# Band attention of a two-layer network: scratch in the layout of the stack, maxima sent before loads, short memsets, masks by selection

## The chip, the core and the metric

The kernel runs on one core of one Trainium2 chip. The metric is the device time of one execution in microseconds; three executions of the kernel before are shown below. TensorE (PE) multiplies matrices into PSUM, VectorE (DVE), ScalarE (ACT) and GpSimd (POOL) work element by element, and SyncE (SP) issues the DMA transfers. Each engine runs its own queue in order and waits on semaphores.

## What is computed

Two layers with a modulated residual each: a Mamba block and a mixture of experts, then an attention over 16 heads of 8 elements and two layers of local attention. The change touches only the attention of the second layer. Its mask, with 4 sequences of 1024 tokens, is

```
blk = i // BLOCK == j // BLOCK          # BLOCK = 32
glob = (i < N_GLOBAL) | (j < N_GLOBAL)  # N_GLOBAL = 4
slide = jnp.abs(i - j) <= WINDOW        # WINDOW = 128
mask = (blk | glob | slide) & (j <= i)
```

so a tile of 128 queries sees its own key block below the diagonal, the key block before it above the diagonal, and the first four keys of the sequence. Softmax with the row maximum subtracted, then the product with the values, follow.

## The kernel before

One stage follows another, with a barrier between them. Three of them matter here.

**Layer norm 3** (`layernorm`, lines 165 to 245): 8 tiles of 512 tokens go PE, ACT, PE, ACT, DVE. Line 237 multiplies, line 239 scales and shifts a tile with one DVE instruction. Beside it GpSimd clears buffers of the next stages (`clear_stacks`, lines 2170 to 2173): `zeros`, all of the key stack `kst` with ones and all of the query stack `qx` with zeros, one memset each. Before this stage a block issues five weight loads on SP (line 2184).

**Rope** (`rope_qkv`, 932 to 1052): 8 tiles of 512 tokens. PE makes queries, keys and their turned partners; DVE multiplies by the tables (line 1017), GpSimd adds the pairs (1034), ACT rounds the sum to a high part `hi` (999), DVE forms the rest `lo` (line 75, called from 1010). SP writes both parts to a DRAM scratch `qk_scratch` (1045, 1046), four transfers a tile. `hi` and `lo` have two buffers: a tile waits until the transfers of the tile two before it have landed (997, 1009). After tile 2, SP issues the first loads of the stacks: the keys of sequence 0 and three chunks of queries (`load_first`, 2165).

**Band attention** (`band_attention`, 1055 to 1390): 32 query tiles g, eight per sequence. The stacks hold, per group of 4 heads, 32 rows: two rows for the negated row maxima (high and low part), then 8 rows each of high, low and high part of the queries against high, high and low part of the keys; the keys have ones in the first two rows. One product of a query stack with a key stack so gives score minus maximum. In step t the queues hold:

- PE, per quarter s of the step: the plain scores of tile t+2 (1178), the scores minus maxima of tile t with queries along the free axis (1190 to 1196; for the key block before, line 1190 first adds the mask by a product), the transposition of the maxima of tile t+1 (1227, in s = 0), the products with the values of the quarter before (1212, 1215), in s = 0 those of tile t-1 with the product for the first four keys.
- DVE: 16 masked row maxima of tile t+2 (1329), in s = 1 the normalisation of tile t-1, in s = 3 preparations for tile t+3 (1338, 1341), and at the end the two parts of the maxima (1348, 1355).
- ACT: the exponentials (1311) and the copy of the transposed maxima to `mT` (1292).
- GpSimd: a selection (1163) that zeroes the masked half of the diagonal block after the exponential.
- SP: at even t first the next chunk of queries (16 transfers, each head group three of 8 rows and one of zeros, lines 912 to 920), at t = 8 and 16 the keys of the next sequence (12 transfers, 923 to 929), and only then the maxima of tile t+1 (8 transfers of one row each, 1147 to 1150). The keys of sequence 1 come at the start of the stage (1135).

The product of 1195 for tile t+1 waits for its maxima (line 1194), so PE's whole queue does.

Of the kernel before, what the change touches and what calls it, by code (L numbers as in the profile page):

```python
# [24 lines left out]
P = 128  # L25
# [881 lines left out]
RING_Q = 3  # L907
MASKED = -1e30
# [3 lines left out]
def load_queries(sp, parts, zeros, qx, n, q_in):  # L912

    for G in range(4):
        for r, z in enumerate((0, 1, 0)):
            sp.dma_start(qx[32 * G + 2 + 8 * r:32 * G + 10 + 8 * r, n % RING_Q, 4 * G:4 * G + 4, :],
                         parts[z, 32 * G:32 * G + 32, n * CHUNK:(n + 1) * CHUNK].rearrange("(e d) n -> d e n", d=DH)
                         ).then_inc(q_in[n % RING_Q], 16)
        sp.dma_start(qx[32 * G:32 * G + 2, n % RING_Q, 4 * G:4 * G + 4, :],
                     zeros[:, :].rearrange("z (e n) -> z e n", e=4)).then_inc(q_in[n % RING_Q], 16)  # L920


def load_keys(sp, parts, kst, b, k_in):

    for G in range(4):
        for r, z in enumerate((0, 0, 1)):
            sp.dma_start(kst[32 * G + 2 + 8 * r:32 * G + 10 + 8 * r, b % 2, :, :],
                         parts[2 + z, 32 * G:32 * G + 32, b * L:(b + 1) * L].rearrange("(e d) n -> d e n", d=DH)
                         ).then_inc(k_in[b % 2], 16)


def rope_qkv(nc, tag, h, qkv_w, rope, qs, k_first, v, vgc, blk, parts, load_first):
# [3 lines left out]
    with PhaseMemory(nc, tag) as m:  # L936
# [18 lines left out]
        g_done = m.sem("g_done")  # L955
        written = [m.sem(f"written{j}") for j in range(2)]
# [7 lines left out]
        with nc.Block() as block:  # L964
# [22 lines left out]
            def _(act):  # L987
                for t in range(NT):
# [5 lines left out]
                    for r in range(2):  # L994
                        act.wait_ge(sum_done, 2 * t + r + 1)
                        if t >= 2:
                            act.wait_ge(written[t % 2], 64 * (t // 2))
                            act.wait_ge(lo_done, 2 * (t - 2) + r + 1)
# [5 lines left out]
            def _(dve):  # L1004
                def halves(t):
                    for r in range(2):
                        dve.wait_ge(hi_done, 2 * t + r + 1)
                        if t >= 2:
                            dve.wait_ge(written[t % 2], 64 * (t // 2))
# [17 lines left out]
            def _(pool):  # L1027
                for t in range(NT):
# [1355 lines left out]
```

## Time and profile before

| | us |
|---|---|
| three executions | 2803.05, 2805.67, 2807.09 |
| their median | 2805.67 |
| the profiled execution | 2794.42 |
| its span, first to last instruction | 2792.3 |

The profile comes from one execution of its own, which took 11.25 us less than the median of the three; 2.1 us of it lie outside the span. Busy times below are those of instructions that the profiler recorded. A row of a timeline shows when an instruction or a merged run of them started, how long it took, on which engine and line, what it wrote and read, and in brackets how long the engine had been idle before it and what ended that.

### The profile page before, as it was taken

How to read it: one execution, taken by the hardware profiler on the slowest of the kernel's cores; microseconds unless marked ns; L12 is line 12 of the kernel's file. 1: busy time of each engine (PE TensorE's matmuls, PEld its weight loads, DVE VectorE, ACT ScalarE, POOL GpSimd, SP SyncE). 2: the span in 40 equal slices, each digit the busy share in tenths (PEclk: the TensorE clock that was granted, in tenths of full speed). 3: DMA queues.
4: the chain of work that ended last, by engine and by line, in shares of the span. 5: the costliest groups of instructions: out<-in, count | busy, mean ns of one | idle time of the engine just before them, and what ended most of it. 6: DMA issues, size and time to landing. Idle time of an engine off the chain costs nothing. (4 is left out here: it accounts for less than half of the span.)

```text
span 2792.3 us, 44683 instructions
## 1 busy us (share of the span) xinstructions
PE 2259.8 (81%) x12108; PEld 1443.1 (52%) x12108; DVE 2020.6 (72%) x5078; ACT 1293.4 (46%) x2291; POOL 895.7 (32%) x631
## 2 busy tenths in 40 slices
PE   7968788779999866977994878888876788888877
PEld 3322222357777524655671656565632566565633
DVE  4658888678888756766765878787834878787844
ACT  4244453446666522433342635454544535354544
POOL 0069999310000232211220615253300516152500
PEclk9879999879999986998997999999998889999989
DMA  1023222122120123011001000000000000000000
GB/s 55 2 92 109 102 90 90 61 63 61 31 61 31 44 86 106 25 36 44 22 10 64 1 1 0 0 0 0 0 23 8 1 1 0 0 0 0 0 1 30
DMA packets 39481, 94.54 MB, mean 34 GB/s; under 512 B 5560, under 2 KB 14032, under 8 KB 38416
## 3 DMA queue, kind: packets, MB, share of 16 engines
q1 hardware_dynamic: 39312, 92.59, 10.3%
q8 instruction: 69, 1.13, 0.2%
q14 instruction: 100, 0.82, 0.1%
HBM read 80.64 MB, written 10.88 MB: 33 GB/s over the span
## 5 line engine op out<-in xcount | busy, mean ns | idle before, releaser
L572 DVE TENSOR_TENSOR_SCAN ms_st<-ms_ring,ms_inp 128x1024 f32<-128x1024 f32 x128 | 289.5, 2284 | 47.8 <-POOL ms_inp L539 35.9
L607 PE MATMUL ms_p_y<-ms_st,k_consts 128*128 128x512 f32 x512 | 258.9, 633 | 76.6 <-DVE ms_st L572 76.4
L539 POOL TENSOR_TENSOR ms_inp<-ms_w,ms_Bb 128x1024 f32<-128x1024 f32 x128 | 296.5, 2377 | 7.4 <-DVE ms_st L572 7.4
L1671 ACT ACTIVATE at_ss<-at_ms,at_nmx 128x128 f32<-128x128 f32 x512 | 169.1, 391 | 223.1 <-DVE at_nmx L1779 223.1
L1847 POOL TENSOR_TENSOR at_oT<-at_oT 128x512 f32<-128x512 f32 x128 | 164.7, 1286 | 335.5 <-DVE at_oT L1717 335.4
L1311 ACT ACTIVATE ba_pT<-ba_p_t 128x512 f32<-128x512 f32 x240 | 131.7, 595 | 234.5 <-PE ba_p_t L1195 234.5
L835 ACT ACTIVATE mo_hid<-mo_p_up,b_gw 128x512 f32<-128x512 f32 x256 | 169.3, 691 | 131.6 <-PE mo_p_up L82 130.8
L1833 POOL TENSOR_TENSOR at_lns<-at_q,d_dc 128x512 f32<-128x512 f32 x128 | 136.5, 1069 | 261.2 <-PE at_bank L1562 258.6
L82 PE MATMUL at_bank<-at_sh_hi,d_qk_w_hi 128*128 128x512 f32 x256 | 143.2, 559 | 94.4 <-DVE at_sh_lo L75 83.8
L1329 DVE CUSTOM_DVE_ANT_0 ba_dump<-ba_p_s,c_cm,ba_gmin 128x256 f32<-128x256 f32 x384 | 163.4, 480 | 77.1 <-PE ba_p_s L1178 74.4
L607 PEld LDWEIGHTS ms_p_y<-ms_st,k_consts 128*128 128x128 f32 x512 | 91.2, 195 | 243.7 <-DVE ms_st L572 170.8
L506 ACT ACTIVATE ms_ring<-a_delta 128x1024 f32<-128x1024 f32 x128 | 131.5, 1028 | 182.9 <-DVE ms_st L572 173.8
L1717 DVE SCALAR_TENSOR_TENSOR at_oT<-at_bank,d_dv,d_tables 128x512 f32<-128x512 f32 x256 | 179.0, 738 | 26.1 <-PE at_bank L82 26.0
L1562 PE MATMUL at_bank<-at_k,at_lns 128*128 (+1 forms) x1024 | 159.6, 306 | 42.3 <-DVE at_v_mid L1741 22.6
L75 DVE TENSOR_TENSOR mo_hid_lo<-mo_hid,mo_hid_hi 128x512 fp32r<-128x512 f32 x256 | 173.5, 692 | 15.5 <-ACT mo_hid_hi L839 10.0
L1163 POOL TENSOR_SCALAR_AFFINE_SELECT ba_pT<-ba_pT 128x512 f32<-128x512 f32 x128 | 81.2, 634 | 303.2 <-ACT ba_pT L1311 303.2
L1562 PEld LDWEIGHTS at_bank<-at_k,at_lns 128*128 128x128 f32 x1024 | 138.0, 210 | 66.7 <-issue 60.0
L1779 DVE CUSTOM_DVE_ANT_0 at_ms<-at_bank,d_masks 128x128 f32<-128x128 f32 x512 | 135.1, 290 | 38.1 <-PE at_bank L1562 19.8
L1766 DVE TENSOR_TENSOR at_rn<-at_bank,at_rs 64x128 f32<-64x128 f32 x512 | 147.9, 289 | 15.0 <-PE at_bank L1587 3.7
L1178 PE MATMUL ba_p_s<-c_kst,c_qx 128*128 128x256 f32 (+1 forms) x512 | 120.2, 324 | 22.6 <-DVE ba_mask_r L70 17.2
L1556 PE MATMUL at_bank<-at_sq,d_dc 128*128 128x512 f32 x256 | 131.9, 597 | 8.1 <-DVE at_ss L1726 8.1
L1644 ACT ACTIVATE at_sq<-at_bank 128x512 f32<-128x512 f32 x128 | 75.0, 586 | 128.5 <-PE at_bank L82 127.7
(243 smaller groups left out, 5390.3 us busy)
## 6 DMA issues: line engine op xcount, KB each, us to landing
ms_Bb<-B_scratch SPq DMA_DIRECT2D x16, 2048.0 KB
mo_wb<-w_scratch SPq DMA_DIRECT2D x8, 2048.0 KB
c_kst<-qk_scratch SPq DMA_DIRECT2D x48, 128.0 KB
c_qx<-qk_scratch SPq DMA_DIRECT2D x192, 32.0 KB
bw_w_full<-in_W SPq DMA_DIRECT2D x2, 2048.0 KB
qk_scratch<-rq_hi SPq DMA_DIRECT2D x16, 256.0 KB
qk_scratch<-rq_lo SPq DMA_DIRECT2D x16, 256.0 KB
c_qx<-ba_mT SPq DMA_DIRECT2D x256, 2.0 KB
```

Source lines behind the costliest of these rows:

```text
L75: return engine.tensor_tensor(lo.bitcast(F32R), full, hi, ALU.subtract)
L82: last = nc.tensor.matmul(out, w[i].bitcast(F32R), x[j].bitcast(F32R), start=start and n == 0, stop=stop and n == 2)
L539: nc.gpsimd.tensor_tensor(inp[:, at % NI, :], w[:, c, :], Bb[:, q % 2, i, :], ALU.mult).then_inc(inp_done, 1)
L572: nc.vector.tensor_tensor_scan(st[:, at % NT, :], ring[place(b, k) % ND][:, :], inp[:, at % NI, :], 0.0, ALU.mult, ALU.add).then_inc(st_do ...
L607: last = nc.tensor.matmul(p_y[:, c, a, :], ident, st[:, at % NT, a * TILE:(a + 1) * TILE], start=False, stop=n == NS - 1)
L835: nc.scalar.activation(hid[:, i, :], p_up[:, i, :], ACT.Gelu_apprx_tanh, bias=bias).then_inc(gelu_done, 1)
L1329: nc.vector.tensor_tensor_reduce(dump[:, u % 2, 0:width], p_s[:, G // 2, G % 2 * W2:G % 2 * W2 + width], mask_s[:, 1 if g % NI8 == 1 else ...
L1562: nc.tensor.matmul(bank[e][:, r * KW:(r + 1) * KW], qm[:, 4 * e + r, :], k[:, r, bass.ds(i * QT + QT - WIN + e * WIN, KW)], start=True, st ...
L1671: nc.scalar.activation(pr[:, s, :], ms[:, s % 4, :], ACT.Exp, bias=nmx[:, s:s + 1], scale=-1.0).then_inc(exp_done, 1)
L1717: last = nc.vector.scalar_tensor_tensor(out=turned[:, n % 2, a, :], in0=bank[2 * a + n % 2][:, :], scalar=W["scales"][:, 2 * z + a:2 * z + ...
L1766: last = nc.vector.tensor_tensor(on[e * WIN:(e + 1) * WIN, 4 * a:4 * a + 4, :].rearrange("q (r z) d -> q r z d", z=2)[:, :, z, :], o[rows, ...
L1847: nc.gpsimd.tensor_tensor(tsum[:, n % 4, :], turned[:, n % 2, 0, :], turned[:, n % 2, 1, :], ALU.add).then_inc(sum_done, 1)
```

## The change

Scratch and loads: the scratch gets the layout of the stack, `[2, 16 heads, 26 rows, T]`, so that a load of queries or keys is 4 transfers of 26 rows. The two rows of zeros (queries) and ones (keys) are written into the scratch once, from a new input `fill`. Rope writes six transfers a tile, `hi` twice. The first loads are split: after tile 2 the keys of sequence 0 and the first chunk of queries, after tile 4 the other two chunks.

Maxima: in a step the maxima of the next tile are issued before the loads of the step, as 4 transfers of two rows. The keys of sequence 1 are loaded at t = 0.

Memsets: layer norm 3 keeps eight memsets of a quarter of one slot each; twelve more stand in GpSimd's queue of the rope stage, two after each of the tiles 0 to 5. `zeros` is gone.

Masks: the block before is masked by a selection after the exponential, as the diagonal block is, except in the second tile of a sequence, which keeps the product. The product with the values then waits for the selection.

```diff
 def load_queries(sp, parts, qx, n, q_in):
     for G in range(4):
-        for r, z in enumerate((0, 1, 0)):
-            sp.dma_start(qx[32 * G + 2 + 8 * r:32 * G + 10 + 8 * r, n % RING_Q, 4 * G:4 * G + 4, :],
-                         parts[z, 32 * G:32 * G + 32, n * CHUNK:(n + 1) * CHUNK].rearrange("(e d) n -> d e n", d=DH)
-                         ).then_inc(q_in[n % RING_Q], 16)
-        sp.dma_start(qx[32 * G:32 * G + 2, n % RING_Q, 4 * G:4 * G + 4, :],
-                     zeros[:, :].rearrange("z (e n) -> z e n", e=4)).then_inc(q_in[n % RING_Q], 16)
+        sp.dma_start(qx[32 * G:32 * G + ROWS, n % RING_Q, 4 * G:4 * G + 4, :],
+                     parts[0, 4 * G:4 * G + 4, :, n * CHUNK:(n + 1) * CHUNK].rearrange("e r n -> r e n")
+                     ).then_inc(q_in[n % RING_Q], 16)
...
                     if t % 2 == 0:
                         pool.wait_ge(sum_done, 2 * t + 2)
                         nc.gpsimd.tensor_copy(k_first[:, t // 2, :], whole_k[:, t % 2, 0:NG4]).then_inc(first_done, 1)
+                    if t in clears:
+                        clear, n = clears[t]
+                        for e in (0, 1) if t % 2 == 0 else (2, 3):
+                            clear(n, e).then_inc(cleared, 1)
...
-                    for r in range(2):
-                        sp.dma_start(parts[2 * r, :, tile(t)], hi[:, t % 2, r, :]).then_inc(written[t % 2], 16)
-                        sp.dma_start(parts[2 * r + 1, :, tile(t)], lo[:, t % 2, r, :]).then_inc(written[t % 2], 16)
-                    if t == 2:
+                    for r, places in enumerate((((0, hi), (1, lo), (2, hi)), ((0, hi), (1, hi), (2, lo)))):
+                        for place, part in places:
+                            sp.dma_start(parts[r, :, 2 + DH * place:2 + DH * (place + 1), tile(t)], part[:, t % 2, r, :]
+                                         ).then_inc(written[t % 2], 16)
+                    if t in loads:
+                        sp.wait_ge(filled, 32)
                         for j in range(2):
-                            sp.wait_ge(written[j], 64)
-                        load_first(sp)
+                            sp.wait_ge(written[j], 96)
+                        loads[t](sp, cleared)
...
+        def selected(g, a):
+            return a == 1 or g % NI8 > 1
...
-                load_keys(sp, parts, kst, 1, k_in)
                 for t in range(-2, NQ):
-                    if t >= 2 and t % 2 == 0 and t // 2 + 2 < N_CHUNK:
-                        sp.wait_ge(t_done, last_block(t - 1, 3) + 1)
-                        load_queries(sp, parts, zeros, qx, t // 2 + 2, q_in)
...
                     if 0 <= t + 1 < NQ:
                         g = t + 1
                         slot, c0 = queries(g)
                         sp.wait_ge(mc_done, g + 1)
-                        for z in range(2):
-                            for G in range(4):
-                                sp.dma_start(qx[32 * G + z:32 * G + z + 1, slot, 4 * G:4 * G + 4, c0:c0 + QT],
-                                             mT[HB * z + 4 * G:HB * z + 4 * G + 4, g % 2, :]).then_inc(m_in[g % 2], 16)
+                        for G in range(4):
+                            sp.dma_start(qx[32 * G:32 * G + 2, slot, 4 * G:4 * G + 4, c0:c0 + QT],
+                                         mT[8 * G:8 * G + 8, g % 2, :]).then_inc(m_in[g % 2], 16)
+                    if t == 0:
+                        load_keys(sp, parts, kst, 1, k_in)
+                    if t >= 2 and t % 2 == 0 and t // 2 + 2 < N_CHUNK:
+                        sp.wait_ge(t_done, last_block(t - 1, 3) + 1)
+                        load_queries(sp, parts, qx, t // 2 + 2, q_in)
...
-                for g in range(NQ):
-                    for s in range(4):
-                        n = number[(g, s, 1)]
+                for n, (g, s, a) in enumerate(blocks):
+                    if selected(g, a):
+                        side = 1 if a else -1
                         pool.wait_ge(exp_done, n + 1)
...
-                    if a == 0:
-                        nc.tensor.matmul(p_t[:, n % RT, :], mask_r[:, 2, :].bitcast(F32R),
-                                         mask_r[:, 1 if g % NI8 == 1 else 0, :].bitcast(F32R).unsqueeze(1
-                                         ).to_broadcast([P, 4, QT]), start=True, stop=False)
+                    by_mask = not selected(g, a)
+                    if by_mask:
+                        nc.tensor.matmul(p_t[:, n % RT, :], mask_r[:, 1, :].bitcast(F32R),
+                                         mask_r[:, 0, :].bitcast(F32R).unsqueeze(1).to_broadcast([P, 4, QT]),
+                                         start=True, stop=False)
...
-                        if a == 0:
+                        if selected(g, a):
+                            pe.wait_ge(cut_done, cuts[n])
+                        else:
                             pe.wait_ge(exp_done, n + 1)
-                        else:
-                            pe.wait_ge(cut_done, 4 * g + s + 1)
...
+            def clear_first():
+                for e in range(4):
+                    clear_keys(0, e).then_inc(cleared, 1)
+                for e in range(4):
+                    clear_queries(0, e).then_inc(cleared, 1)
+
+            clears = {t: [(clear_queries, 1), (clear_queries, 2), (clear_keys, 1)][t // 2] for t in range(6)}
...
+                        for r in range(2):
+                            sp.dma_start(parts[r, :, 0:2, :], d["fill"][r:r + 1, :, :].to_broadcast([HB, 2, T])
+                                         ).then_inc(filled, 16)
```

## Rows read from the trace of the kernel before

**Rows 1.** Busy time by stretch: us, PE, PEld, DVE, ACT, POOL, clock, DMA, GB/s
```profile
994.00:1072.00 78.00, 41.95 (x136) 22.49 (x136) 38.05 (x52) 14.19 (x28) 24.03 (x20) 0.77 0.44 145
1105.00:1468.00 363.00, 312.03 (x4767) 237.91 (x4755) 245.65 (x1129) 138.46 (x297) 78.03 (x123) 0.95 0.11 27
```

**Rows 2.** What PE waited for, 1080 to 1468 us; us in total, times, longest
```profile
PE ba_p_t L1195 <- DMA c_qx<-ba_mT: 44.8, 13, 14.4
```

**Rows 3.** Timeline, PE; two of those waits; start us, us, engine, line
```profile
1122.79 0.49 PE L1195 MATMUL ba_p_t<-c_qx,c_kst 128*128 128x512 f32 x1 [1.37 <-DMA c_qx<-ba_mT]
...
1202.49 0.80 PE L1195 MATMUL ba_p_t<-c_qx,c_kst 128*128 128x512 f32 x1 [14.22 <-DMA c_qx<-ba_mT]
```

**Rows 4.** Timeline, the SP queue, around the second key load and one later step
```profile
1177.26 0.96 SPq L916 DMA_DIRECT2D c_qx<-qk_scratch  x3
...
1184.31 4.21 SPq L927 DMA_DIRECT2D c_kst<-qk_scratch  x12
1188.57 21.40 SPq L1149 DMA_DIRECT2D c_qx<-ba_mT  x16
...
1306.59 4.88 SPq L1149 DMA_DIRECT2D c_qx<-ba_mT  x8
```

**Rows 5.** Busy time by stretch: key load, scratch writes, after the key load
```profile
1077.00:1086.00 9.00, 5.88 (x21) 4.75 (x21) 7.06 (x38) 0.02 (x1) 3.25 (x5) 0.50 0.51 127
1065.00:1071.00 6.00, 0.00 (x0) 0.00 (x0) 0.47 (x1) 0.00 (x0) 0.00 (x0) 0.59 0.94 350
...
1200.00:1202.00 2.00, 0.00 (x0) 0.00 (x0) 0.00 (x0) 0.00 (x0) 0.00 (x0) 0.50 0.02 4
```

**Rows 6.** Busy time of one undisturbed step
```profile
1431.74:1442.28 10.54, 10.54 (x174) 8.34 (x166) 8.85 (x43) 4.63 (x10) 2.54 (x5) 1.00 0.02 4
```

**Rows 7.** Timeline of that step
```profile
1433.06 1.09 ACT L1311 ACTIVATE ba_pT<-ba_p_t 128x512 f32<-128x512 f32 x2 [1.40 <-PE ba_p_t L1195]
...
1434.21 0.63 POOL L1163 TENSOR_SCALAR_AFFINE_SELECT ba_pT<-ba_pT 128x512 f32<-128x512 f32 x1 [1.85 <-ACT ba_pT L1311]
...
1435.97 0.43 PE L1212 MATMUL ba_p_o<-ba_pT,ba_vpad 128*32 128x128 f32 x8
...
1437.31 0.16 DVE L75 TENSOR_TENSOR ba_m<-ba_nmx,ba_m 128x16 fp32r<-128x16 f32 x1
1437.33 0.40 PE L1190 MATMUL ba_p_t<-ba_mask_r 128*128 128x512 f32 x1
...
1437.57 0.39 PE L1195 MATMUL ba_p_t<-c_qx,c_kst 128*128 128x512 f32 x1
...
1438.26 0.27 PE L1227 MATMUL ba_p_x<-k_consts,ba_m 128*32 128x128 f32 x1
...
1439.11 0.25 ACT L1292 ACTIVATE ba_mT<-ba_p_x 32x128 fp32r<-32x128 f32 x1
...
1440.65 0.48 DVE L1329 CUSTOM_DVE_ANT_0 ba_dump<-ba_p_s,c_cm,ba_gmin 128x256 f32<-128x256 f32 x1 [1.32 <-PE ba_p_s L1178]
```

**Rows 8.** Line 1190: duration ns min/median/max, first and last start
```profile
L1190 PE MATMUL ba_p_t<-ba_mask_r x112: 390/396/628, 1101.6 to 1462.1; 128*128 128x512 f32 x112
```

**Rows 9.** The scaled rows h of layer norms 3 and 4, same columns
```profile
L239 DVE TENSOR_SCALAR ch_h<-ln_xn,k_mod x8: 545/546/10782, 968.5 to 993.1; 128x512 f32<-128x512 f32 x8
L239 DVE TENSOR_SCALAR d_y<-ln_xn,k_mod x8: 545/546/548, 1493.2 to 1506.4; 128x512 f32<-128x512 f32 x8
```

**Rows 10.** Timeline, GpSimd in layer norm 3
```profile
968.63 10.33 POOL L2173 MEMSET c_qx<- 128x12288 f32 x1
```

**Rows 11.** Timeline of the rope stage: GpSimd, SP, ScalarE
```profile
1014.12 1.28 POOL L1034 TENSOR_TENSOR c_qs<-rq_turned 128x512 f32<-128x512 f32 x1 [1.43 <-DVE rq_turned L1017]
...
1019.31 1.27 POOL L1034 TENSOR_TENSOR c_qs<-rq_turned 128x512 f32<-128x512 f32 x1 [2.25 <-DVE rq_turned L1017]
...
1019.61 4.97 SPq L927 DMA_DIRECT2D c_kst<-qk_scratch  x12
...
1051.60 0.63 ACT L999 ACTIVATE rq_hi<-c_qs 128x512 fp32r<-128x512 f32 x1 [27.41 <-issue]
```

More of the change, by code:

```diff
@@ L907, with load_queries, rope_qkv @@
 RING_Q = 3
+ROWS = 2 + 3 * DH
 MASKED = -1e30
 MASKED_R = -float(2 ** 100)
-def load_queries(sp, parts, zeros, qx, n, q_in):
+def load_queries(sp, parts, qx, n, q_in):
     for G in range(4):
-        for r, z in enumerate((0, 1, 0)):
-            sp.dma_start(qx[32 * G + 2 + 8 * r:32 * G + 10 + 8 * r, n % RING_Q, 4 * G:4 * G + 4, :],
-                         parts[z, 32 * G:32 * G + 32, n * CHUNK:(n + 1) * CHUNK].rearrange("(e d) n -> d e n", d=DH)
-                         ).then_inc(q_in[n % RING_Q], 16)
-        sp.dma_start(qx[32 * G:32 * G + 2, n % RING_Q, 4 * G:4 * G + 4, :],
-                     zeros[:, :].rearrange("z (e n) -> z e n", e=4)).then_inc(q_in[n % RING_Q], 16)
+        sp.dma_start(qx[32 * G:32 * G + ROWS, n % RING_Q, 4 * G:4 * G + 4, :],
+                     parts[0, 4 * G:4 * G + 4, :, n * CHUNK:(n + 1) * CHUNK].rearrange("e r n -> r e n")
+                     ).then_inc(q_in[n % RING_Q], 16)
 def load_keys(sp, parts, kst, b, k_in):
     for G in range(4):
[L926 to L932, printed above, removed]
+        sp.dma_start(kst[32 * G:32 * G + ROWS, b % 2, :, :],
+                     parts[1, 4 * G:4 * G + 4, :, b * L:(b + 1) * L].rearrange("e r n -> r e n")).then_inc(k_in[b % 2], 16)
+def rope_qkv(nc, tag, h, qkv_w, rope, qs, k_first, v, vgc, blk, parts, filled, loads, clears):
     NT = T // TILE
@@ L955, in rope_qkv @@
         g_done = m.sem("g_done")
+        cleared = m.sem("cleared")
         written = [m.sem(f"written{j}") for j in range(2)]
@@ L1072, in band_attention @@
         nmx = m.sb("nmx", [P, 2, HB])
-        m32 = m.sb("m32", [P, 2, 2, HB])
+        m32 = m.sb("m32", [P, 2, 4, 2, 4])
         mT = m.sb("mT", [2 * HB, 2, QT])
@@ L1114, in has_global @@
             return g % NI8 > 1
+        def selected(g, a):
+            return a == 1 or g % NI8 > 1
         blocks = [(g, s, a) for g in range(NQ) for s in range(4) for a in (0, 1) if a or has_prev(g)]
         number = {key: n for n, key in enumerate(blocks)}
+        cuts = [sum(selected(g, a) for g, s, a in blocks[:n + 1]) for n in range(len(blocks))]
         globals_before = [sum(has_global(f) for f in range(g)) for g in range(NQ + 1)]
@@ L2162, in build, with clear_queries, clear_keys, load_first @@
             cleared = c.sem("cleared")
+            filled = c.sem("filled")
             blk = cc[0:NH, HB:HB + P]
-            def load_first(sp):
-                load_keys(sp, parts, kst, 0, k_in)
-                for n in range(RING_Q):
-                    load_queries(sp, parts, zeros, qx, n, q_in)
-            def clear_stacks():
-                nc.gpsimd.memset(zeros[:, :], 0.0).then_inc(cleared, 1)
-                nc.gpsimd.memset(kst[:, :, :, :], 1.0).then_inc(cleared, 1)
-                nc.gpsimd.memset(qx[:, :, :, :], 0.0).then_inc(cleared, 1)
+            def clear_queries(n, e):
+                return nc.gpsimd.memset(qx[:, n, 4 * e:4 * e + 4, :], 0.0)
+            def clear_keys(n, e):
+                return nc.gpsimd.memset(kst[:, n, e, :], 0.0)
+            def clear_first():
[4 more added lines that the diff above has]
+            clears = {t: [(clear_queries, 1), (clear_queries, 2), (clear_keys, 1)][t // 2] for t in range(6)}
+            def load_first(sp, done):
+                load_keys(sp, parts, kst, 0, k_in)
+                load_queries(sp, parts, qx, 0, q_in)
+            def load_later(sp, done):
+                sp.wait_ge(done, 8)
+                for n in (1, 2):
+                    load_queries(sp, parts, qx, n, q_in)
             with PhaseMemory(nc, "ch_") as ch:
@@ L2292, in layout @@
     mask_s[:, 1, 0:QT][(jj >= ii) | (jj < NG4)] = 0
-    mask_t = np.full((P, 2, QT), MASKED_R, f)
-    mask_t[:, 0][ii >= jj] = 0
-    mask_t[:, 1][(ii >= jj) | (ii < NG4)] = 0
+    mask_t = np.where((ii >= jj) | (ii < NG4), f(0), f(MASKED_R))
     ones_pad = np.zeros((P, 4, 4, DH), f)
@@ L2349, in layout @@
         "cm": c(cm),
+        "fill": c(np.stack([np.zeros((2, T), f), np.ones((2, T), f)])),
         "out_w1": c(i["L1_attn_out_w"].T),
```

59 lines of the change are left out of this document (30 added, 29 removed).

## The prediction

> **What bounds the kernel now.** I read the stages first. The change touches the stretch from 958 to 1468 us, and two parts of it carry the argument [rows 1]: the rope stage, where PE is busy 42 of 78 us at a mean clock of 0.77 of full speed and nothing else fills the time, and band attention, where PE is busy 312 of 363 us. So in band attention PE is the bound, and the question is what fills the missing 51 us. The list of what PE waited for answers it: 44.8 us in 13 waits are for the maxima that SP sends to the query stack [rows 2]. There are two kinds. Eleven last 1.2 to 2.1 us, one before every second tile; two, at the key loads, last 14.2 and 14.4 us [rows 3].
>
> The SP queue shows why [rows 4]. At t = 8 the query transfers start at 1177.26, the key transfers at 1184.31, and the maxima only at 1188.57: 7.05 us of issuing queries and 4.26 us of issuing keys stand ahead of the maxima. The maxima themselves take 4.88 us for 8 issues, 0.61 each. Behind a key load there is a second queue: the transfers engage half of the DMA engines (share 0.51) at 127 GB/s, while the scratch writes engage nearly all (0.94) at 350 GB/s [rows 5]. The keys of a sequence are 12 x 131 KB = 1.57 MB, 12.4 us at 127 GB/s; the engines have nothing left only by 1200, and PE goes on at 1202.49 [rows 3, 5].
>
> An undisturbed step takes 10.54 us, PE is busy in all of it at full clock, DVE in 8.85 and GpSimd in 2.54 [rows 6].
>
> **The change part by part.**
>
> **Maxima ahead of loads: 48 us.** In a step the copy to mT starts 2.1 us after the old maxima were split (1437.31 to 1439.11, plus 0.25 to the end) [rows 7], some 2.4 us into the step. Four issues at 0.61 are 2.4 us, so all are out at 4.8 us. In the long wait PE went on within 2.5 us of the engines running empty [rows 3, 5]; I take 2 us for landing. The maxima are there at about 7 us of a step of about 10, and the cover is 3 us. The loads move behind them: 8 issues at 0.35 (4.21/12) are 2.8 us, and a chunk is wanted two steps later. After a key load the next maxima stand behind 1.70 + 0.43 MB. They are issued 12.4 us after the step began, the loads 4.8 us after, and they are wanted at 20. At 127 GB/s the loads end at 4.8 + 16.8 = 21.6 and PE waits about 4 us at t = 9 and 17; at 203 GB/s (13 engines at the 15.9 GB/s that one of 8 showed) they end at 15.3 and it doesn't wait. The row with 8 rows a transfer kept 8 engines busy, so I take 26 = 2 x 13 rows to give 13. The Trainium skill, "DMA: Bandwidth & Descriptors", section "Why a DMA increments its semaphore by 16 and not by 1", says that a DMA uses the largest number up to 16 that divides the slowest dimension of both sides; the share of 0.51 agrees with 8. By it the loads get 13 engines and the maxima, two rows from eight, two instead of four, which speaks against this part. So the term is 44.8 us, and some 1.5 us after each of the two long waits, where the first product took 0.80 instead of 0.49 us because the clock had fallen to its 1.2 GHz level [rows 3]: 48 us. Bounds 40 (both key loads keep 4 us) and 50.
>
> **Selection for the block before: 17 us.** Of 112 mask products [rows 8] 16 stay, 96 go, three quarters of the 32 tiles with four each. A product starts 0.24 us before the next [rows 7], so a step loses 0.96 us of PE work, 23 us in 24 steps, if PE remains the bound. It doesn't everywhere. DVE finishes the parts of the maxima at 1437.47, the transposition runs at 1438.26 with its weights some 0.2 us before, so there are 0.5 us of slack; DVE then starts the next quarter at 1440.65 after 1.32 us of waiting, and works without a gap until the next parts [rows 7]. That loop, parts, transposition, values, scores, maxima, parts, takes 10.54 - 0.5 = 10.0 us, and PE alone would take 9.6. In the tiles 2 to 4 of a sequence DVE has its full list and the loop sets 10.0: a gain of 0.5 each. In the tiles 5 to 7 some of the preparations, or the width of the maxima, fall away, and I take 0.96. Four sequences times (1.5 + 2.9) are 17.5. GpSimd gets 96 more selections of 0.63 us, 61 us of its free time; in a step 2.54 becomes 5.1 of 10. The new wait stands on PE ahead of the values, with the scores of the next tiles queued behind it. Two exponentials end at 1433.6 and 1434.15; two selections would end at 1434.3 and 1434.9; the values start at 1435.97, or 0.5 earlier without masks [rows 7]. That leaves 0.5 us, so it costs nothing. Bounds 0 (PE waits for the selection what it saved) and 23.
>
> **Memsets in layer norm 3: 9.6 us.** One scaling took 10.78 us instead of 0.55, beside the query memset of 10.33 us [rows 9, 10]. From the first scaled tile to the last it is 24.6 us here and 13.2 in layer norm 4, which has no memset [rows 9]. Eight pieces of 1024 elements at 10.33/12288 us are 6.9 us and end near 968, when DVE's first scaling is due. The gain is between 10.2 and 11.4, I take 10.5. Two more issues ahead of the stage (line 2184) are 2 x 0.45, judged by the 0.61 and 0.35 of [rows 4], and lie on the path: -0.9.
>
> **Rope: 12 us.** Before, SP issued 60 transfers after tile 2, from 1019.61 on, and ACT stood still for 27.4 us until 1051.60 for its buffers [rows 11]. That goes: 8 issues after tile 2 and 8 after tile 4, 2.8 us each. What is late next is the DMA engines. A tile now writes 6 x 262 KB = 1.57 MB, 4.2 us at 372 GB/s (350/0.94) [rows 5], against a tile time of 5.2 us (1014.12 to 1019.31) [rows 11]. The first loads are 2.13 MB, 10.5 us at 203 GB/s, the later ones 0.85 MB, 4.2 us. On the old clock: writes of tile 2 from 1017.6 to 1022, loads to 1033, tile 3 to 1037, tile 4 to 1041, loads to 1045.5. Tile 5 waits for the buffers of tile 3 until 1038.5 and writes to 1050, tile 6 to 1054, tile 7 to 1058.3. With landing and barrier the stage ends at 1060.5 instead of 1072. Bounds: +18 if the loads run at the rate of the writes, -6 if the six writes of a tile, scattered over 26-row blocks, take 6.5 us. The twelve memsets of 0.86 us go in pairs of 1.7 into gaps of GpSimd of 1.43 and 2.25 us [rows 11]; if they held up DVE as the row of layer norm 3 shows, 6 x 1.7 = 10 us of compute, they would fall into the wait of tile 5, which is as long. The Trainium skill, "SBUF — State Buffer", section "Who interferes with whom", has it that a DVE instruction with two SBUF inputs contends only with a GpSimd instruction that reads SBUF; by that these memsets hold up nothing, and the trace has no row for it.
>
> The smaller mask copy, the two-row `m32` layout and the keys of sequence 1 at t = 0 (wanted six steps later) I cost at nothing: the start of band attention waits for the memsets of `vpad`, which stay.
>
> **Sum.** 48 + 17.5 + 9.6 + 12 = 87 us. The profiled execution took 2794.4 us (span 2792.3 and 2.1 around it), so 2707; the median of the runs lies 11.3 us above it, and I carry that over: 2719.
>
> **The rivals.**
>
> *Writes fill the DMA engines.* The rope stage moves 15.6 MB instead of 11.2, and then loses 6 us instead of gaining 12. For it: the share of 0.94 during the writes; against it: 4.2 is less than 5.2 us. Time 2737.
>
> *The loop between GpSimd and PE takes the mask's gain.* If a selection starts 0.5 us late (GpSimd serves both blocks in order), PE waits and the masks bring nothing: 2736. Against it: GpSimd was idle 1.85 us before its selection.
>
> *Maxima late after all.* Two rows to a transfer may run on half as many engines as one row of four heads did. Behind the keys the old ones took at most 2.5 us [rows 3, 5]; twice that is 5, and they land at 10 us instead of 7. That costs up to 0.5 us in each of 31 steps, and 4 us at each key load stay: 24 us, 2743.
>
> *Slower: the 26 rows are split narrowly.* Every transfer of a stack in the trace has a number of rows that is a power of two. If only powers of two count, 26 rows give 2 engines, 32 GB/s. A sequence needs 1.70 + 4 x 0.43 = 3.4 MB, 106 us against 78 of compute, and the first 2.13 MB hold up the start of band attention by 66 us. Four sequences then take about 425 us of transfers after 1021, and the last tiles follow: the stage ends near 1485 instead of 1468, less the 10 of the layer norm, and with maxima behind every load some 20 us more: 2830. It decides from 3 engines down; from 4 on the kernel is faster than before.
>
> **How the numbers follow.** The forecast of 2719 gets 0.60, the full writes 0.15, the selection 0.11, the late maxima 0.10, the narrow split 0.04. The bounds of the terms sum to 50 + 23 + 10.5 + 18 = 101 at best, and rarely all at once, 2704; the three milder rivals end at 2743. With some 7 us on either side for the spread between chips and of two together the range is 2696 to 2750. A difference of 0.2%, 5.6 us, is about what a measurement of this kernel can tell from none. Faster 0.95, same 0.01, slower 0.04.
>
> **What would show it.** Right: PE's list of waits has no maxima, or under 10 us; steps of tiles 2 to 4 at 10.0 us, 5 to 7 under 9.8; no scaling above 1.5 us in layer norm 3; a share near 0.8 during a key load; ACT's wait in rope under 12 us. Wrong: waits of PE for selections, a share near 0.13 during loads, or the last writes of rope landing later than 65 us after its start.

## The result

| | us |
|---|---|
| before, median of 4 executions | 2804.36 (2794.18 to 2807.09) |
| after, median of 4 executions | 2707.84 (2702.17 to 2713.57) |
| ratio, 95% interval | 0.966 (0.963 to 0.970) |
| span of the profiled execution, before and after | 2792.3, 2711.9 |

The medians differ by 96.5 us, the two profiled spans by 80.4. In the changed stretch, from SP's first issue of it to the first product of the projection, 510.4 us became 424.3: 86.1 less, where 87 were predicted. The other 10 us of the medians' difference are in no trace: the stages that no edit touches vary by more than that from one execution to the next (below). By part, with bounds from the timelines; a step of band attention runs from one normalised tile to the next, and the 2.6 us from the last one to the projection did not change:

| part of the stretch | before | after | gain | predicted |
|---|---|---|---|---|
| SP's first issue to layer norm 3's first product | 2.7 | 4.4 | -1.7 | -0.9 |
| layer norm 3, to the first product of rope | 33.9 | 23.0 | 10.9 | 10.5 |
| rope, to the first memset of band attention | 77.3 | 73.9 | 3.4 | 12 |
| from there to the first scores | 7.2 | 3.7 | 3.5 | 0 |
| first scores to the first normalised tile | 26.2 | 25.8 | 0.4 | 0 |
| 31 steps of band attention | 360.5 | 291.0 | 69.5 | 65.5 |

The same two stretches as in [rows 1], after (us, PE, PEld, DVE, ACT, POOL, clock, DMA, GB/s): PE is now busy in 286 of 293 us, at full clock.

```profile
990.00:1064.00 74.00, 43.36 (x136) 22.82 (x136) 37.61 (x52) 14.09 (x28) 34.12 (x32) 0.80 0.68 211
1094.00:1387.00 293.00, 286.30 (x4641) 217.17 (x4639) 241.88 (x1125) 139.31 (x296) 134.82 (x219) 0.99 0.15 36
```

What PE waited for in band attention (us in total, times, longest). The maxima, 44.8 us in [rows 2], have 0.3 left; the selections cost 0.2.

```profile
PE ba_p_t L1203 <- DMA c_qx<-ba_mT: 0.3, 1, 0.3
PE ba_p_o L1220 <- POOL ba_pT L1170: 0.2, 1, 0.2
```

The SP queue at the second key load, and the eight us after it. Against [rows 4] the maxima stand first, and 8 issues take 3.3 us instead of 28 in 11.3. Against [rows 5] the loads have a share of 0.86 and 176 GB/s instead of 0.51 and 127.

```profile
1158.13 2.57 SPq L1148 DMA_DIRECT2D c_qx<-ba_mT  x4
1160.75 1.68 SPq L916 DMA_DIRECT2D c_qx<-qk_scratch  x4
1162.47 1.65 SPq L924 DMA_DIRECT2D c_kst<-qk_scratch  x4
...
1165.00:1173.00 8.00, 8.00 (x123) 6.11 (x123) 7.78 (x37) 4.04 (x9) 2.54 (x4) 1.00 0.86 176
```

One full step, as in [rows 6], takes 9.85 us instead of 10.54. GpSimd is busy in 4.92 of it, as predicted (5.1).

```profile
1346.00:1355.85 9.85, 9.85 (x162) 7.58 (x160) 8.65 (x41) 4.73 (x10) 4.92 (x9) 1.00 0.01 4
```

In layer norm 3 no scaling takes longer than 0.55 us ([rows 9]: 10.78), and the short memsets ([rows 10]: one of 10.33) are over after 7.2 us.

```profile
L239 DVE TENSOR_SCALAR ch_h<-ln_xn,k_mod x8: 545/546/547, 975.5 to 988.7; 128x512 f32<-128x512 f32 x8
...
967.33 3.62 POOL L2178 MEMSET c_kst<- 128x1024 f32 x4 [393.27 <-SPq L188]
970.90 3.63 POOL L2175 MEMSET c_qx<- 128x1024 f32 x4
```

### The profile page after: what moved, and what is told of

It is laid out like the page before. It is cut to its first block and busy times, and to the rows that moved or that the text cites. A ratio compares the mean times of both kernels' runs of the same rounds, so it can differ in the third digit from the quotient of the medians.

```text
span 2711.9 us, 44296 instructions
## 1 busy us (share of the span) xinstructions
PE 2234.9 (82%) x12012; PEld 1421.4 (52%) x12012; DVE 2003.6 (74%) x5078; ACT 1294.4 (48%) x2291; POOL 952.1 (35%) x744
## 5 line engine op out<-in xcount | busy, mean ns | idle before, releaser
L1170 POOL TENSOR_SCALAR_AFFINE_SELECT ba_pT<-ba_pT 128x512 f32<-128x512 f32 x224 | 138.3, 634 | 172.7 <-ACT ba_pT L1319 171.4
L1726 DVE SCALAR_TENSOR_TENSOR at_oT<-at_bank,d_dv,d_tables 128x512 f32<-128x512 f32 x256 | 179.0, 738 | 24.8 <-PE at_bank L82 24.7
L75 DVE TENSOR_TENSOR mo_hid_lo<-mo_hid,mo_hid_hi 128x512 fp32r<-128x512 f32 x256 | 173.5, 692 | 14.8 <-ACT mo_hid_hi L839 9.1
L2178 POOL MEMSET c_kst<- 128x1024 f32 x8 | 7.3, 950 | 393.3 <-SPq L188 393.3
```

What stands on the lines that cost most here:

```text
L75: return engine.tensor_tensor(lo.bitcast(F32R), full, hi, ALU.subtract)
L1726: last = nc.vector.scalar_tensor_tensor(out=turned[:, n % 2, a, :], in0=bank[2 * a + n % 2][:, :], scalar=W["scales"][:, 2 * z + a:2 * z + ...
```

## The experiments

Each kernel was profiled in one execution; the last two were timed in 6 and 5. Each is read in its own stage, as in the table above, since the unchanged stages behind the stretch took 1310 to 1329 us from one profiled execution to the next. The rope stage, where a kernel leaves it as in the changed one, took 72.1 to 74.8 us in four executions, 73.4 on average; differences are taken from that.

### The order on the SP queue

In the changed kernel, loads ahead of the maxima again:

```diff
+                load_keys(sp, parts, kst, 1, k_in)
                 for t in range(-2, NQ):
-                    if 0 <= t + 1 < NQ:
...
-                    if t == 0:
-                        load_keys(sp, parts, kst, 1, k_in)
                     if t >= 2 and t % 2 == 0 and t // 2 + 2 < N_CHUNK:
...
                         load_keys(sp, parts, kst, t // NI8 + 1, k_in)
+                    if 0 <= t + 1 < NQ:
...
```

> The changed kernel with the loads of queries and keys issued ahead of the maxima again, and the keys of sequence 1 ahead of the loop; the stack layout (4 transfers a load) and all else stay. Theory A (few transfers are enough for ordinary tiles, the order matters at the key loads alone): 4 query issues at 0.42 us and 0.43 MB at 184 GB/s put 4 us ahead of the maxima, which the cover of about 3 us and the shorter maxima (2.6 instead of 4.9 us) take, so the steps stay at 9.85 us; at t = 8 and 16 some 2.13 MB at 184 GB/s (11.6 us) and 3.4 us of issues stand ahead of the maxima and PE waits 3 to 6 us each. Band attention from the first normalise to the last: 291 + 7 to 12 us. Theory B (the order carries the whole 48 us, as the prediction's sum has it): 1 to 2 us in every second step and 10 or more at each key load, 30 us or more in all.

Measured: 301.8 us for the 31 steps, 10.8 more. All of it is in the steps of the key loads, 15.9 and 13.8 us; no other step is longer by more than 0.4. PE's waits for maxima:

```profile
PE ba_p_t L1202 <- DMA c_qx<-ba_mT: 7.5, 2, 5.2
```

The other way round, the kernel before with the order alone changed:

```diff
-                load_keys(sp, parts, kst, 1, k_in)
                 for t in range(-2, NQ):
+                    if 0 <= t + 1 < NQ:
...
+                    if t == 0:
+                        load_keys(sp, parts, kst, 1, k_in)
                     if t >= 2 and t % 2 == 0 and t // 2 + 2 < N_CHUNK:
...
                         load_keys(sp, parts, kst, t // NI8 + 1, k_in)
-                    if 0 <= t + 1 < NQ:
...
```

> The kernel before with nothing changed but the order on the SP queue: maxima ahead of the loads, and the keys of sequence 1 at t = 0; 16 and 12 transfers a load, masks and memsets as before. Theory A (the order alone removes the waits): the 11 short waits go, the long ones of 14 us shrink to 1 to 4 us each (28 issues are 11 us, 2 MB at 127 GB/s another 16); band attention 360 - 45 + 2 to 8, so 318 to 324 us. Theory B (without the layout the waits come back one tile later, since SP is still issuing loads when the next maxima are ready): 335 us or more, with PE waiting for maxima in the odd tiles instead.

Measured: 347.7 us, 12.8 less than before. Of the short waits three of 0.4 to 0.6 us are left, but three long ones stand one tile behind a key load (steps of 18.2, 24.8 and 25.0 us). On the SP queue the query issues take the 7 us up to the keys, and PE goes on 14 us after the first issue of the next maxima, right behind the keys:

```profile
PE ba_p_t L1196 <- DMA c_qx<-ba_mT: 33.4, 6, 13.0
...
1194.62 1.15 SPq L916 DMA_DIRECT2D c_qx<-qk_scratch  x3
...
1201.87 4.20 SPq L927 DMA_DIRECT2D c_kst<-qk_scratch  x12
1206.11 21.43 SPq L1142 DMA_DIRECT2D c_qx<-ba_mT  x16
...
1220.06 0.80 PE L1196 MATMUL ba_p_t<-c_qx,c_kst 128*128 128x512 f32 x1 [12.77 <-DMA c_qx<-ba_mT]
```

So theory A holds in the first kernel, theory B in the second: the order by itself is worth 11 to 13 us, with either layout. The rest of what the waits cost comes from the layout: fewer and wider loads, and maxima in four issues instead of eight. How much of it each of these two brings was not tried apart.

### The masks

The mask products put back (112 instead of 16):

```diff
         def selected(g, a):
-            return a == 1 or g % NI8 > 1
+            return a == 1
...
```

> The changed kernel with GpSimd selecting in the block of the tile itself alone, and the mask products of the kernel before back on PE for the block before (112 instead of 16). Theory A (a loop through PE, ACT and DVE sets the step, masks off the path in part): band attention 291 + 15 to 19 us, steps of tiles 2 to 4 at 10.5 us instead of 9.85, those of tiles 5 to 7 up by 0.7 to 1. Theory B (PE's own work alone sets every step): 0.96 us in each of 24 steps, + 23 us. Theory C (GpSimd's selections cost as much as the masks): under + 5 us.

Measured: 308.1 us, so the selection is worth 17.0. The full steps stand at 10.54 us again, as before where nothing was waited for: theory A. The kernel also showed what nobody had asked: the copy of the masks is 256 elements wide again, and the first scores come 7.2 us after the start of band attention, as before, instead of 3.7. The two casts in DVE's timeline of the changed kernel, beside GpSimd's memsets of `vpad`:

```profile
1064.29 7.11 POOL L1162 MEMSET ba_vpad<- 128x4096 f32 x2 [13.65 <-POOLq L50]
...
1064.33 3.55 DVE L70 CAST ba_mask_r<-c_cm 128x128 fp32r<-128x128 f32 x1 [11.93 <-PEq L50]
1064.47 3.48 DVE L70 CAST ba_mask_r<-k_consts 128x128 fp32r<-128x128 f32 x1
```

In this kernel the second one starts only as the first ends, and takes as long as the second memset of `vpad`, of which GpSimd does two in 7.11 us in either kernel. Why a copy of half the width lets the second start beside it is not shown:

```profile
1057.35 7.11 POOL L1162 MEMSET ba_vpad<- 128x4096 f32 x2 [13.68 <-POOLq L50]
...
1057.38 3.62 DVE L70 CAST ba_mask_r<-c_cm 128x256 fp32r<-128x256 f32 x1 [11.53 <-PEq L50]
1060.92 3.60 DVE L70 CAST ba_mask_r<-k_consts 128x128 fp32r<-128x128 f32 x1
```

What sets the new step of 9.85 us was tried with less work on DVE:

```diff
-                    nc.vector.reciprocal(rs[:, :], p_o[:, g % 2, QT:2 * QT])
+                    nc.vector.tensor_copy(rs[:, :], p_o[:, g % 2, QT:2 * QT])
```

> The changed kernel with a copy in the place of the reciprocal of the row sums (the output is multiplied by the sums instead of divided by them): DVE has some 0.7 of its 8.65 busy us less in a step. Theory A (the prediction's loop through DVE and PE sets the steps of tiles 2 to 4): those steps shrink from 9.85 to 9.6 us or less, the steps of tiles 5 to 7 hardly. Theory B (PE alone sets the step, its work is 9.85 us): no step changes by more than 0.05 us.

Measured: a copy takes 0.29 instead of 0.95 us, and 12 of the steps that took 9.85 take 9.60; the steps of 9.86 and 9.50 in the later tiles stay, those of 8.85 take 8.60, and two behind a key load grow, to 10.9 and 11.0. PE shows no gap in a step of 9.85 us, yet DVE's list sets it in part: theory A.

### The memsets and the fill

```diff
-                for e in range(4):
-                    clear_keys(0, e).then_inc(cleared, 1)
-                for e in range(4):
-                    clear_queries(0, e).then_inc(cleared, 1)
+                nc.gpsimd.memset(kst[:, :, :, :], 0.0).then_inc(cleared, 1)
+                nc.gpsimd.memset(qx[:, :, :, :], 0.0).then_inc(cleared, 1)
...
-            clears = {t: [(clear_queries, 1), (clear_queries, 2), (clear_keys, 1)][t // 2] for t in range(6)}
+            clears = {}
...
```

> The changed kernel with the stacks cleared in layer norm 3 by two long memsets (kst 8192 and qx 12288 elements a partition) as the kernel before did, and none in the rope stage. Theory A (a long memset holds up the scalings of layer norm 3; the pieces in the rope stage cost nothing): layer norm 3 from its first product to the first one of the rope stage 33 to 34 us instead of 23, one scaling of 10 us or more, and the rope stage within 1 us of 77.6. Theory B (the pieces have cost the rope stage part of what they gave): the rope stage gets 2 to 8 us shorter, since GpSimd has 11 us less to do in it.

Measured: layer norm 3 takes 33.0 us, 10.0 more, and rope 72.7, inside the spread of the stage: theory A.

```profile
969.75 6.92 POOL L2181 MEMSET c_kst<- 128x8192 f32 x1 [395.03 <-POOLq L2198]
976.61 10.34 POOL L2182 MEMSET c_qx<- 128x12288 f32 x1
```

### The rope stage

Each half written once, the loads in two transfers a group:

```diff
-                    for r, places in enumerate((((0, hi), (1, lo), (2, hi)), ((0, hi), (1, hi), (2, lo)))):
+                    for r, places in enumerate((((0, lo), (1, hi)), ((0, hi), (1, lo)))):
...
-        sp.dma_start(qx[32 * G:32 * G + ROWS, n % RING_Q, 4 * G:4 * G + 4, :],
+        for to, a, b in ((10, 0, 16), (0, 8, 18)):
+            sp.dma_start(qx[32 * G + to:32 * G + to + b - a, n % RING_Q, 4 * G:4 * G + 4, :],
...
```

> The changed kernel with each half written once to the scratch (4 instead of 6 writes a tile, 1.05 instead of 1.57 MB); a load then reads the high halves twice, in 2 transfers of 16 and 10 (queries) or 16 and 8 (keys) rows for each group instead of one of 26; the rows of the maxima lie behind the first 8 rows, and the ones of the key stack come from the memset. Theory A (the DMA engines bound the rope stage): 11.4 instead of 15.6 MB at the 264 GB/s of the stage of the changed kernel (15.6 MB from 1005 to 1064) is 16 us less, so from its first product to the first scores of band attention 60 to 64 instead of 77.6 us. Theory B (a write's latency and the two buffers set it): 3 us less or nothing. Band attention itself stays at 291 us within 3, since 8 issues at 0.42 still end long before the chunk is wanted; if the narrower transfers matter, the steps after a key load grow by 1 to 4 us.

Measured: rope 72.0 us, 1.4 less, no more than the spread, and band attention 312.8, 21.7 more, with steps of 14.8, 19.8 and 18.0 us behind the key loads. A third fewer bytes written gained next to nothing, since the loads became slower: neither theory by itself, and the last clause of the expectation was far too mild. At the end of a key load, where only transfers of 8 rows are left, the share is half (columns as above):

```profile
1178.00:1181.00 3.00, 0.00 (x0) 0.00 (x0) 0.00 (x0) 0.00 (x0) 0.00 (x0) 0.50 0.51 66
```

Whether transfers of few rows or their number did it, in the loads of queries (shown) and of keys alike:

```diff
-        sp.dma_start(qx[32 * G:32 * G + ROWS, n % RING_Q, 4 * G:4 * G + 4, :],
+        for a in (0, 13):
+            sp.dma_start(qx[32 * G + a:32 * G + a + 13, n % RING_Q, 4 * G:4 * G + 4, :],
...
```

> The changed kernel with each transfer of 26 rows split into two of 13 rows: the same rows, bytes and engines, twice the issues (8 a load), as the kernel with four writes a tile had. Theory A (that kernel's long steps after a key load came from its narrower transfers of 8 and 10 rows and what they read): the DMA share at a key load is 0.8 again, its steps stay under 11 us and band attention at 291 to 296. Theory B (they came from twice the issues and descriptors): 15 to 20 us steps at t = 1, 9 and 17 again, band attention near 310.

Measured: steps of 17.6, 19.9 and 19.4 us, band attention 317.1, rope, whose loads are split too, 76.0. During the key load the share is that of the changed kernel, and the rate not much over half of it:

```profile
1183.00:1192.00 9.00, 4.10 (x76) 3.26 (x75) 4.78 (x26) 1.84 (x4) 1.27 (x2) 0.84 0.85 102
```

So it isn't the number of engines, and theory B holds in its outcome. The packets aren't more either: at t = 8 both kernels load the keys in 416 packets of 4096 bytes, but one takes 0.53 us (median) here and 0.33 in the changed kernel. Why they are slower stays open.

A third pair of buffers:

```diff
-        hi = m.sb("hi", [P, 2, 2, TILE])
+        hi = m.sb("hi", [P, 3, 2, TILE])
...
-                        if t >= 2:
-                            act.wait_ge(written[t % 2], 96 * (t // 2))
+                        if t >= 3:
+                            act.wait_ge(written[t % 3], 96 * (t // 3))
...
```

> The changed kernel with three instead of two buffers for the high and low halves in the rope stage (tile 5 then waits for the writes of tile 2, which land before the loads, tile 6 for those of tile 3); all else stays. Theory A (the loads in the DMA queues hold up the writes of tile 3 and with them the buffers of tile 5): ACT's wait of 14.5 us goes or shrinks to under 6, and the gap in the DMA share at 1048 to 1053 us closes, so the stage from its first product to band attention's first scores is 5 to 9 us shorter than 77.6. Theory B (bytes through the DMA engines set the end, whoever waits): the wait moves to another tile and the stage stays within 2 us of 77.6.

Measured: rope 69.0 us, 4.4 less. Theory A had ACT's wait gone or under 6 us; it moves instead from tile 5 (14.48 us) to tile 6, as theory B had it:

```profile
1033.85 0.63 ACT L996 ACTIVATE rq_hi<-c_qs 128x512 fp32r<-128x512 f32 x1 [13.49 <-issue]
```

But the transfers of the stage leave no gap (the changed kernel had a share of 0.18 from 1048 to 1053 us), and the gain is closer to theory A's, so neither holds whole:

```profile
1003.00:1050.00 47.00, 23.75 (x83) 12.73 (x81) 26.57 (x36) 9.91 (x19) 23.64 (x22) 0.77 0.97 302
```

The loads later:

```diff
-                         {2: load_first, 4: load_later}, clears)
+                         {5: load_first, 7: load_later}, clears)
```

> The changed kernel with the first loads issued behind the writes of tile 5 instead of tile 2, and the later ones behind tile 7 instead of tile 4, so that no buffer that ACT still needs waits behind a load. Theory A (the loads hold up the buffers): tiles go on every 5 us, the writes of tile 5 are issued near 1030 us, the first loads (2.13 MB at some 230 GB/s) take 9 us, tiles 6 and 7 another 9; the stage ends near 1055 instead of 1064 us, and first product to first scores is 67 to 71 instead of 77.6 us. Theory B (the sum of all bytes sets the end): the gap of 5 us in the DMA share is all there is to gain, 72 to 74 us. Theory C (the loads come too late for band attention): PE waits for the query stack at the start, and nothing or less than 2 us is left.

Measured: rope 70.8 us, 2.6 less; 74.5 from its first product to the first scores, near theory B. On top of that the two fill issues moved as well, from the block ahead of layer norm 3 to the start of SP's part of rope:

```diff
-                            sp.dma_start(parts[r, :, 0:2, :], d["fill"][r:r + 1, :, :].to_broadcast([HB, 2, T])
...
+                for r in range(2):
+                    sp.dma_start(parts[r, :, 0:2, :], fill[r:r + 1, :, :].to_broadcast([HB, 2, T])).then_inc(filled, 16)
                 for t in range(NT):
                     sp.wait_ge(lo_done, 2 * t + 2)
...
```

> The kernel with the late loads, and the two issues that fill the constant rows of the scratch moved from ahead of layer norm 3 to the start of SP's part of the rope stage, where SP idles until the first halves are ready. Theory A (the two issues lie on the path ahead of layer norm 3): from SP's first issue of the stretch to layer norm 3's first product 3.1 instead of 4.39 us, the rest as with the late loads. Theory B (the constants' landing, not the issuing, is what layer norm 3 waits for): no difference there; and if 1 MB of fill then collides with the first writes, the rope stage gets up to 4 us longer.

Measured: 2.8 us from SP's first issue to the first product instead of 4.4, and 70.1 us for rope: theory A, 1.6 us.

### All that helped, together

```diff
-                pe.wait_ge(mask_done, 2)
...
+                        if g == 1 and s == 0:
+                            pe.wait_ge(mask_done, 2)
...
+                for n in (1, 2):
+                    load_queries(sp, parts, qx, n, q_in)
                 for t in range(-2, NQ):
...
+                    if t == -2:
+                        upper(nc.vector, mask_r[:, 0, :], mask_t).then_inc(mask_done, 1)
+                        upper(nc.vector, mask_r[:, 1, :], ident).then_inc(mask_done, 1)
```

The three buffers and the late fill are those of above, and `load_later` behind tile 4 is gone.

> The changed kernel with four edits that the experiments point to: three buffers for the halves in the rope stage; the two fill issues at the start of SP's part of the rope stage; the later query loads (chunks 1 and 2) issued first thing in band attention instead of behind tile 4; the two casts of the masks behind the maxima of the first tile on DVE, with PE waiting for them ahead of its first mask product instead of ahead of everything. Theory A (each acts in its own place): 1.6 us from the fill; 4.9 us from the third buffer; 4 to 5 us of DMA time and issues less in the rope stage; 3.5 us less from the start of band attention to its first scores, since the casts stood behind the memset of vpad: together 13 to 15 us, so a profile stretch from SP's first issue to the projection of 410 instead of 424 us, and a ratio to the kernel before near 0.961. Theory B (the first scores only move the wait to the next thing that is late, the landing of the first loads or the maxima's products behind vpad): 6 to 9 us. Theory C (the later loads collide with the maxima of tile 0 at the start): the first steps of band attention get 2 to 4 us longer.

Measured: the stretch takes 409.4 us, 15.0 less than in the changed kernel: theory A. Rope takes 63.8 us; the first scores come 0.2 us after the start of band attention instead of 3.7, of which 1.7 are given back before the first normalised tile. The median of 6 executions is 2694.4 us, the ratio to the kernel before 0.962 (0.958 to 0.965), against 0.966 (0.963 to 0.970): in the stretch the gain is plain, in the total the intervals overlap. The transfers of the rope stage now leave no gap:

```profile
997.00:1043.00 46.00, 27.62 (x98) 14.87 (x97) 30.44 (x42) 11.66 (x23) 27.47 (x25) 0.81 0.95 303
```

Rows of the scratch 20 instead of 16 KB apart, on top of that:

```diff
-            parts = nc.dram_tensor("qk_scratch", [2, HB, ROWS, T], F32, kind="Internal").ap()
+            parts = nc.dram_tensor("qk_scratch", [2, HB, ROWS, T + 1024], F32, kind="Internal").ap()
```

> The combined kernel with nothing changed but the distance between two rows of the scratch in DRAM: 20 KB instead of 16 KB (each row 4096 values and 1024 that nothing uses). Theory A (rows 16 KB apart collide in DRAM, which is why a load runs at 13 to 14 GB/s per engine and two transfers of 13 rows at 8): key load in band attention above 220 instead of 178 GB/s at the same share of 0.81 to 0.88, the steps at t = 8 and 16 at 9.7 instead of 10.2 to 10.5 us, the loads in the rope stage at 280 instead of 190 to 235 GB/s, and that stage 3 to 5 us shorter. Theory B (the rate of an engine depends on the form of the transfer, not on the distance of the rows): rates and steps as in the combined kernel, all within 3%, and the rope stage within 1 us.

Measured: 410.7 us for the stretch, ratio 0.962 (0.959 to 0.965), key loads at a share of 0.82 and 184 GB/s. Theory B: for loads of 26 rows the distance of the rows doesn't matter.

## Why the prediction held, and where it didn't

**The sum** was 87 us and 86.1 came, but its terms missed, rope by 9 us one way, the steps and the start of band attention by 4 each the other, so that part is luck. **The forecast** of 2719 is 11 us above the median, and all of that is the step that carried over 11.3 us between the profiled execution and the median. Without it the forecast would have been 2707. The profiled execution of before lay at the lower end of its four, that of after at the upper end: the difference belongs to the execution and not to the kernel.

**Maxima ahead of loads (48).** The waits went, and with them 52.5 us (69.5 less the 17.0 of the masks). The size was near, the name on it wrong: by the two experiments on the order, the order is worth 11 to 13 us and the layout the other 40. The step that failed is the one that has the maxima there at 7 us because they are first; it didn't ask whether four issues of 0.42 us ahead of them would have made them late. They don't: with the loads first every ordinary step stays at 9.85. Its "PE waits about 4 us" was for 8 issues at 127 GB/s, which no run had; in the kernel before with the order changed, with 28 issues, PE waited 12.8, because the keys were issued only behind 4.9 us of maxima and 7 us of queries. The 4.5 us by which the term was short: each long wait cost 2 us beside itself, not 1.5, and each of the eleven short ones some 0.4, which the sum left out.

**13 engines.** A share of 0.86 where 13 of 16 would be 0.81, and 0.51 where 8 rows were left. By the Trainium skill, "DMA: Bandwidth & Descriptors", section "Why a DMA increments its semaphore by 16 and not by 1", a transfer uses the largest number of engines up to 16 that divides the slowest dimension of both sides; both shares are near what that gives. The rate of 203 GB/s was too high, 176 came; the cover of a step took it. The narrow split is out, and so are late maxima: two rows from eight caused 0.3 us of waits.

**Selection (17.5).** 17.0, by the mechanism named: 9.85 where the loop was put at 10.0, and 9.60, what PE alone was put at, without the reciprocal. The loop through GpSimd is out.

**Memsets (10.5), fill (-0.9).** 10.9, and 10.0 when undone. The fill costs 1.6 to 1.7: two such issues take 1.24 us, not 0.9.

**The smaller mask copy** was costed at nothing, because the start of band attention waits for the memsets of `vpad`. It waits for one of them now instead of both: 3.5 us. The step failed in not asking how many.

**Rope (12).** 3.4 in the stage. The wait of tile 5 was to end 43.7 us after rope's first product and ended at 47.9. Most of that was lost ahead of the loads. A tile's writes were put at 4.2 us, from 372 GB/s, against a tile time of 5.2. They moved 311 GB/s at a share of 0.95, which is 5 us a tile, so the tiles began to queue. The writes of tile 2 were to be done 27.2 us after rope's first product (990.36) and to land some 1.5 later; they had landed at 31.8, where ACT's wait of tile 4 ends (the row at 1022.18). From there the first loads and the writes of tile 3, 3.7 MB, took 16.1 us, not 15, at a full share and 223 GB/s. Then "tile 6 to 54" failed: that tile 6 is ready when tile 5 is written. Behind the wait in ACT's queue stands the copy of V, so PE waits too, and DVE makes the low half of tile 6 only behind the `turned` of tile 7, for which PE must first run its products, 8 in 5.6 us, most of that at a granted clock of 0.5, the lower of its two levels. The low half is there at 1051.2, and the DMA engines had idled from 1048 on (the windows have their columns as above):

```profile
1008.00:1013.00 5.00, 2.54 (x6) 0.76 (x4) 3.79 (x7) 0.76 (x2) 4.94 (x6) 1.00 0.95 311
...
1022.18 0.63 ACT L996 ACTIVATE rq_hi<-c_qs 128x512 fp32r<-128x512 f32 x1 [3.96 <-issue]
...
1038.30 0.63 ACT L996 ACTIVATE rq_hi<-c_qs 128x512 fp32r<-128x512 f32 x1 [14.48 <-issue]
...
1039.98 2.07 PE L973 MATMUL rq_p_v<-ch_qkv_w,ch_h 128*128 128x128 f32 x8 [11.52 <-ACT c_v L998]
...
1042.61 5.59 PE L968 MATMUL rq_p_qk<-ch_h,ch_qkv_w 128*128 128x512 f32 x8
...
1049.44 1.75 DVE L75 TENSOR_TENSOR rq_lo<-rq_whole_k,rq_hi 128x512 fp32r<-128x512 f32 x1
...
1023.00:1032.00 9.00, 5.00 (x17) 2.33 (x16) 6.20 (x8) 0.81 (x2) 7.71 (x8) 1.00 0.97 223
...
1048.00:1053.00 5.00, 1.08 (x9) 0.86 (x7) 4.23 (x6) 1.75 (x3) 2.11 (x2) 1.00 0.18 46
```

The third buffer closes this gap of 5 us and brings 4.4; the rest of the miss is the 4.2 us by which the wait of tile 5 ended late. The rival of full DMA engines had the bound right and the size wrong, since it lost 6 us instead of gaining. Two of the signs named in advance spoke against this term: ACT's wait was 14.5 us, not under 12, and the last writes landed 72.7 us after the stage's first product, past the 65 that were to count as wrong.

The memsets in rope hold up nothing. The stage is no shorter without them, though that alone says little, since the transfers set its end. The timelines of the changed kernel say more: DVE's subtraction for the low half, with two inputs in SBUF, takes 0.68 us beside a memset and 1.76 beside an addition of GpSimd, which reads SBUF. That agrees with the Trainium skill, "SBUF — State Buffer", section "Who interferes with whom", by which a DVE instruction with two inputs in SBUF contends with a GpSimd instruction that reads SBUF and not with one that only writes it.

```profile
1013.32 1.84 POOL L2175 MEMSET c_qx<- 128x1024 f32 x2
...
1013.85 0.68 DVE L75 TENSOR_TENSOR rq_lo<-rq_whole_k,rq_hi 128x512 fp32r<-128x512 f32 x1
...
1019.33 1.65 POOL L1031 TENSOR_TENSOR rq_whole_k<-rq_turned 128x512 f32<-128x512 f32 x1 [0.45 <-DVE rq_turned L1014]
...
1019.76 1.76 DVE L75 TENSOR_TENSOR rq_lo<-rq_whole_k,rq_hi 128x512 fp32r<-128x512 f32 x1
```

## To carry to other kernels

Before an order on a queue is changed, count what stands in the queue: here fewer and wider transfers removed the same waits that the order was to remove, and only the largest load needed both. Where a stage is full of transfers, a stall in the middle costs what is behind it in every engine's queue, and here a third buffer was worth about the length of the gap in the DMA share (5 us), not that of the wait (14.5). Undo each part by itself even where the sum is right, since terms that miss in opposite directions look like agreement.

## What was not expected

- The same 26 rows took 1.7 times as long in two transfers of 13 rows as in one: a share of 0.85 and 0.86, 102 GB/s against 176. Rows 20 KB apart in DRAM gave the same as 16 KB, but that was tried with 26 rows a transfer and not with 13; what the cause is was not settled.
- An issue of a transfer on SP isn't of one price: 0.42 us for a load of 26 rows in band attention, 0.63 for the same in rope while the DMA engines were full, and 0.62 for a fill.
- The stages behind the stretch, which no edit touches, took 1310 to 1329 us: 1310 with three buffers at a mean granted clock of 0.93, 1329 in the combined kernel at 0.91, with the same 4560 products recorded. Here are 100 us of them, from 800 us behind the first product of the projection, in the changed kernel and in the one with three buffers, at 0.86 and 0.97:

```profile
2187.31:2287.31 100.00, 82.04 (x324) 56.49 (x323) 75.60 (x191) 48.06 (x92) 41.32 (x31) 0.86 0.00 0
```

```profile
2176.66:2276.66 100.00, 78.80 (x352) 54.29 (x350) 79.40 (x212) 49.85 (x98) 42.43 (x32) 0.97 0.00 1
```
